# Starting a second attention stage's first projections inside the last rounds of the first

**Profile.** The page is one execution under the profiler, slowest core; times in us unless marked ns, Lnnn a source line. Parts: engine busy times, 40 slices in busy tenths (PEclk is TensorE's granted clock), DMA queues, the critical chain, the costliest instruction groups (busy, mean ns, idle before and its releaser), DMA issues. The chain is left out here.

```text
span 4447.4 us, 129633 instructions
## 1 busy us (share of the span) xinstructions
PE 4117.1 (93%) x46216; PEld 3379.9 (76%) x46216; DVE 3535.0 (79%) x13895; ACT 3140.3 (71%) x6279; POOL 2886.3 (65%) x4576
## 2 busy tenths in 40 slices
PE   8999999999999969999999987999999997999999
PEld 6777777777777757777777766778878876999998
DVE  7999999999999959999989885777777774555555
ACT  5777777777777748888888875777777775444443
POOL 4777777777777647777777765676776762444444
PEclk8999999999999989999999998999999998999999
DMA  5444444444444447677676746888889872222221
GB/s 138 121 126 124 121 127 121 124 127 120 125 126 122 112 99 167 159 167 171 164 168 162 169 121 161 191 195 197 192 195 196 193 175 88 72 72 72 72 72 53
DMA packets 1082953, 608.79 MB, mean 137 GB/s; under 512 B 64664, under 2 KB 1082056, under 8 KB 1082312
## 3 DMA queue, kind: packets, MB, share of 16 engines
q1 hardware_dynamic: 1071896, 595.70, 55.0%
q10 hardware_dynamic: 10416, 4.80, 0.5%
HBM read 175.66 MB, written 117.54 MB: 66 GB/s over the span
## 5 line engine op out<-in xcount | busy, mean ns | idle before, releaser
L1016 ACT ACTIVATE mha_probs<-mha_bank 128x512 f32<-128x512 f32 x1024 | 610.8, 600 | 295.5 <-DVE mha_bank L1187 161.0
L1172 DVE CUSTOM_DVE_ANT_0 l_junk<-l_bank,mask 128x256 bf16<-128x256 f32 x2048 | 776.0, 417 | 35.3 <-PE l_bank L848 19.8
L1016 ACT ACTIVATE l_probs<-l_bank 128x512 f32<-128x512 f32 x1024 | 600.2, 593 | 160.5 <-DVE l_bank L1187 149.8
L1187 DVE TENSOR_TENSOR l_bank<-l_bank,mask0t 128x512 f32<-128x512 f32 x832 | 572.7, 688 | 6.3 <-PE l_bank L880 3.9
L1172 DVE CUSTOM_DVE_ANT_0 mha_junk<-mha_bank,mask 128x128 bf16<-128x128 f32 x2048 | 462.1, 284 | 31.3 <-PE mha_bank L848 30.9
L848 PE MATMUL mha_bank<-mha_stack 96*128 96x128 bf16 (+1 forms) x4096 | 357.7, 221 | 84.8 <-DVE mha_max_parts L1172 50.3
L1590 ACT ACTIVATE ffn_hidden<-ffn_h,ffn_b_s 128x512 f32<-128x512 f32 x256 | 176.3, 689 | 356.0 <-PE ffn_h L1537 345.1
L1320 POOL TENSOR_TENSOR mha_yproj<-mha_yproj,mha_parts 128x512 f32<-128x512 f32 x252 | 293.0, 1163 | 195.1 <-ACT mha_parts L989 191.3
L880 PE MATMUL mha_bank<-mha_stack 99*128 99x128 bf16 (+1 forms) x4096 | 397.5, 221 | 17.8 <-DMA mha_stack<-mha_max_rows 12.1
L1187 DVE TENSOR_TENSOR mha_bank<-mha_bank,mask1t 128x512 f32<-128x512 f32 x512 | 354.8, 693 | 71.0 <-PE mha_bank L880 66.5
L880 PE MATMUL l_bank<-l_stack 99*128 99x128 bf16 x4096 | 402.4, 220 | 7.4 <-ACT l_probs L1016 3.4
(11 more groups left out here) (201 smaller groups left out, 11360.4 us busy)
## 6 DMA issues: line engine op xcount, KB each, us to landing
mha_stack<-mha_parts SPq DMA_DIRECT2D x1536, 128.0 KB, 3.5
l_stack<-l_parts SPq DMA_DIRECT2D x1024, 64.0 KB
l_stack<-l_parts SPq DMA_DIRECT2D x256, 128.0 KB
rows_o<-mha_resid SPq DMA_DIRECT2D x64, 512.0 KB, 3.5
cols_o<-mha_y_t SPq DMA_DIRECT2D x128, 256.0 KB, 3.0
l_x_pad<-in_x SPq DMA_DIRECT2D x64, 256.0 KB, 3.4
l_c_pad<-in_ctx SPq DMA_DIRECT2D x64, 256.0 KB, 3.1
l_resid<-in_x_t SPq DMA_DIRECT2D x64, 256.0 KB, 3.0
```

The costliest lines, as they stand in the source:

```text
L1016: nc.scalar.activation(probs[:, i % RING, :], tbank[i % 2][:, :], ACT.Exp).then_inc(att_exp, 1)
L1172: ins = nc.vector.tensor_tensor_reduce(out=junk[:, i % 2, cols], in0=sbank[i % 2][:, cols], in1=mask, scale=1.0, scalar=LOWEST, op0=ALU.ad ...
L1187: nc.vector.tensor_tensor(bank_, bank_, mask.unsqueeze(1).to_broadcast([P, 4, P]), ALU.add).then_inc(att_masked, 1)
```

**Starting point.**

| what | value |
|---|---|
| time, median of 3 runs | 4445.45 us (4444.32 to 4449.31) |
| profiled execution: its own time | 4449.19 us |
| profiled execution: span | 4447.4 us |
| PE busy | 4117.1 us (93%) |
| DVE busy | 3535.0 us (79%) |
| ScalarE (ACT) busy | 3140.3 us (71%) |
| GpSimd (POOL) busy | 2886.3 us (65%) |
| mean granted TensorE clock | 0.983 |

**Computes.**

```python
# first stage (8 heads, grouped convolutions over the feature axis, causal mask)
qh, kh, vh = gconv(x, wq), gconv(ctx, wk), gconv(ctx, wv)
o = softmax(qh.T @ kh / sqrt(8) - 1e9 * mask) @ vh
x = layernorm(o + x.T) * gamma + beta
# second stage (16 heads of depth 16), q = k = v = x
logits = (x @ wq + bq) @ (x @ wk + bk).T / 4 + mask1 * -1e9
out1 = layernorm(x + (softmax(logits) @ (x @ wv + bv)) @ wo + bo)
# third stage: the same with keys and values from ctx, queries from out1; then
# out2 -> relu(out2 @ w1 + b1) @ w2 + b2 -> layernorm
```

**Patch.** While the first stage plays its last full round and its drain, the second stage's rounds -3 and -2 are interleaved with it (`overlap=2`); in the drain all engines but TensorE run them three slots later (`lag=3`). The tiles that these rounds write (`xin`, `x_rounded`, `yproj`, `parts0`) are allocated beside the first stage's tiles; the rest is allocated after it. The PSUM banks become one set for all attention stages, and the second stage swaps its work and score banks. Round -1 begins the second block: its first fills are issued there, one side of the first half by ScalarE's queue and the other fills by SyncE's. The bias setup at the end of the first stage moves from behind the drain into its slots 8 and 11. The second stage's 64 warm-up matmuls go. Rounding of the second unit moves to the start of round -1.

```diff
-def play(nc, eng, n, before, program, begun, ahead):
+def play(nc, eng, n, before, program, started, ahead, overlap, ahead_starts, lag):
     start, slots = program
-    if not begun:
+    if not started:
         start()
     def body(t):
-        if ahead is not None and t.number() == n - 2:
+        if ahead is not None and ahead_starts and t.number() == n + 1 - overlap:
             ahead[0]()
-        if ahead is not None and t.number() >= n - 2:
-            for _ in itertools.zip_longest(slots(t), ahead[1](Unit(-2, 1).plus(t.number() - n + 2))):
+        if ahead is not None and t.number() >= n + 1 - overlap:
+            later = range(lag if t.number() == n else 0)
+            for _ in itertools.zip_longest(slots(t), itertools.chain(
+                    later, ahead[1](Unit(-2, 1).plus(t.number() - n - 1 + overlap)))):
                 pass
...
+    c["shared"].update(xin=sb_mid("mha_xin", [P, 2, 2, TOK]), x_rounded=sb_mid("mha_x_rounded", [P, 2, 2, TOK], F32R),
+                       yproj=sb_mid("mha_yproj", [P, 2, TOK]), parts0=sb_mid("mha_parts0", [P, 4, 3, TOK], BF16))
...
-    if phase == 2:
+    if phase == 1:
         work, sbank = sbank, work
...
+    def fill_side(eng, u, half, side):
...
+        wait(eng, split_done, projected(u, GROUPS * (side + 1) - 1))
+        for s, part, sides in FILLS:
+            if sides[-1] == side:
+                eng.dma_start(stack[s:STACK:len(SLOTS), u.par, side_of(sides), tokens],
+                             parts[u.par][:, GROUPS * sides[0]:GROUPS * (sides[-1] + 1), part, tokens]
+                             ).then_inc(stack_in[u.par][half], 16)
...
+            if phase == 1 and t.number() == -1:
+                fill_side(sp, t.plus(1), 0, 0)
+                fill_stack(t.plus(1), 1)
+                fill_ones(0, 1)
...
+            if phase == 1 and t.number() == -3:
+                load(t.plus(3), 0)
+                load(t.plus(4), 0)
+            elif exists(t.plus(3), N) and (phase != 1 or t.number() != -2):
...
         def start():
-            if phase == 1:
-                pe.wait_ge(c["weights_in"][name], 16 * 4)
-                pe.wait_ge(c["next_w_lo"], len(w_parts))
...
-                for n in range(WARM_UP):
+                for n in range(WARM_UP if conv else 0):
...
+                    if u.number() == 0 and phase == 1:
+                        pe.wait_ge(c["next_w_lo"], len(w_parts))
+                        pe.wait_ge(stage0["score_max"], c["stage0_scores"])
...
+                if conv and t.number() == N and slot == 8:
+                    pe.wait_ge(att_exp, CHUNKS * N)
+                    c["setup"]["turn_bias"](pe, tbank[0])
                 yield
-            if conv and t.number() == N:
-                pe.wait_ge(score_max, CHUNKS * N)
-                c["setup"]["turn_bias"](pe, sbank[0])
...
+            if phase == 1 and t.number() == -1:
+                fill_side(act, t.plus(1), 0, 1)
+                round_x(t.plus(2))
...
+                if conv and t.number() == N and slot == 11:
+                    c["setup"]["add_bias"](dve, tbank[0])
                 yield
-            if conv and t.number() == N:
-                c["setup"]["add_bias"](dve, sbank[0])
...
-            if phase == 1 and t.number() == -3:
+            if phase == 1 and t.number() == -1:
                 for s in c["signals"][0].values():
                     pool.sem_clear(s)
+                rest_of_x(t.plus(2))
...
-                run(nc, attention(nc, top, l0, c, io, 0))
-            c["shared"] = {}
-            second, third = (attention(nc, top, mid, c, io, phase) for phase in (1, 2))
-            run(nc, second, ahead=third)
-            run(nc, third, begun=True)
+                first = attention(nc, top, l0, c, io, 0)
+                second = attention(nc, top, mid, c, io, 1)
+                run(nc, first, ahead=second, overlap=2, lag=3)
+            second["allocate"]()
+            third = attention(nc, top, mid, c, io, 2)
+            run(nc, second, before=1, ahead=third, overlap=3, ahead_starts=True)
+            run(nc, third, before=0, started=True)
```

More of the change, by code:

```diff
@@ L141, in wait, with iterations @@
     eng.wait_ge(sem, value)
-def iterations(nc, eng, n, before, after, body, begun=False):
-    for t in range(0 if begun else -before, n + after):
+def iterations(nc, eng, n, before, after, body):
+    for t in range(-before, n + after):
         body(Unit(t // 2, t % 2))
-def play(nc, eng, n, before, program, begun, ahead):
+def play(nc, eng, n, before, program, started, ahead, overlap, ahead_starts, lag):
     start, slots = program
-    if not begun:
+    if not started:
         start()
     def body(t):
-        if ahead is not None and t.number() == n - 2:
+        if ahead is not None and ahead_starts and t.number() == n + 1 - overlap:
             ahead[0]()
-        if ahead is not None and t.number() >= n - 2:
-            for _ in itertools.zip_longest(slots(t), ahead[1](Unit(-2, 1).plus(t.number() - n + 2))):
+        if ahead is not None and t.number() >= n + 1 - overlap:
+            later = range(lag if t.number() == n else 0)
+            for _ in itertools.zip_longest(slots(t), itertools.chain(
+                    later, ahead[1](Unit(-2, 1).plus(t.number() - n - 1 + overlap)))):
                 pass
@@ L166, in body @@
                 pass
-    iterations(nc, eng, n, before, 1, body, begun)
+    iterations(nc, eng, n, before, 1, body)
 class WorkBanks:
@@ L446, in attention @@
     signals = c["signals"][phase % 2]
-    stage1 = c["signals"][1]
+    stage0, stage1 = c["signals"]
     def sem(n):
@@ L488, in x_part @@
         return xin[:, half, :, :].bitcast(F32R) if part else x_rounded[:, half, :, :]
-    resid = sb("resid", [P, 2, TILES * W])
     yproj = sb("yproj", [P, 2, TOK])
[L492 to L503, removed]
-    if phase == 2:
[L505 to L519, removed]
+    parts = [sb("parts0", [P, HALVES, 3, TOK], BF16)]
+    resid = stack = vals = junk = units_row = max_parts = max_rows = probs = heads_out = recips = None
@@ new lines, in attention, with allocate @@
+    merged = merged_t_parts = merged_t = z = stats = moments = rstd = shift = y = y_t = None
+    def allocate():
+        nonlocal resid, stack, vals, junk, units_row, max_parts, max_rows, probs, heads_out, recips
+        nonlocal merged, merged_t_parts, merged_t, z, stats, moments, rstd, shift, y, y_t
+        parts.append(sb("parts1", [P, HALVES, 3, TOK], BF16))
+        resid = sb("resid", [P, 2, TILES * W])
+        stack = sb("stack", [P, 2, 2 * H, TOK], BF16)
+        vals = sb("vals", [P, 2, TILES, H, D + 1])
+        if phase != 2:
+            junk = sb("junk", [P, 2, 512], BF16)
+        units_row = own("units_row", [3, 2 if phase == 2 else 1, TOK if conv else P], BF16)
+        max_parts = sb("max_parts", [P, TILES, 3, H])
+        max_rows = sb("max_rows", [3 * H, 2 * P], BF16)
+        probs = sb("probs", [P, RING, 512])
+        heads_out = sb("heads_out", [P, 2, QUADS * P])
+        recips = sb("recips", [P, H])
+        merged = sb("merged", [P, 2, H * D])
+        if phase == 2:
+            merged_t_parts = sb("merged_t_parts", [P, 2, 2, P], F32R)
+        else:
+            merged_t = sb("merged_t", [P, 2, P])
+        z = sb("z", [P, 2, W])
+        stats = sb("stats", [P, 2, 6])
+        moments = sb("moments", [P, 2, 2])
+        rstd = sb("rstd", [P, 2, 1])
+        shift = sb("shift", [P, 2, 1])
+        y = sb("y", [P, 2, TILES, W])[:, :, :, :] if conv else resid[:, :, :].rearrange("p a (b d) -> p a b d", b=TILES)
+        y_t = sb("y_t", [P, 2 if conv else 1, TILES * W])
@@ L520, in attention @@
+    if phase != 1:
+        allocate()
+    bank = c["banks"]
     work, sbank, tbank, pvbank, fbank = bank[0:2], bank[2:4], bank[4:6], bank[6], bank[7]
-    if phase == 2:
+    if phase == 1:
         work, sbank = sbank, work
@@ L647, in projected @@
         return HALVES * u.u + i + 1
+    def fill_side(eng, u, half, side):
+        tokens = slice(2 * half * P, 2 * (half + 1) * P)
+        if side == 0:
+            wait(eng, att_mm, CHUNKS * (u.u - 2) + 8 * (half + 1) if u.number() not in (0, 1) else 0)
+            if phase == 2:
+                eng.dma_start(stack[STACK:SCORED, u.par, side_of((1,)), tokens],
+                             mask2_units[u.u][:, tokens].unsqueeze(1).to_broadcast([3, H, 2 * P])
+                             ).then_inc(stack_in[u.par][half], 16)
[4 more added lines that the diff above has]
+                             parts[u.par][:, GROUPS * sides[0]:GROUPS * (sides[-1] + 1), part, tokens]
+                             ).then_inc(stack_in[u.par][half], 16)
     def sync_program(sp):
@@ L660, in load @@
                     wait(sp, work_mm, work_count(u.plus(-1), "project", GROUPS - 1))
-            elif n == 0 and exists(u.plus(-2), N):
+            if phase == 1 and u.number() in (0, 1):
+                for p in range(2):
```

(69 more changed lines are left out.)

**Outcome.** The kernel needs nearly the same time, 0.27% less.

| | before | after |
|---|---|---|
| time, median of 13 runs beside each other | 4448.49 us (4443.17 to 4451.91) | 4436.54 us (4431.18 to 4439.88) |
| profiled execution: span | 4447.4 us | 4436.3 us |
| last values products of the first stage to the seam | 11.58 us | 19.97 us |
| seam to first score of the second stage | 27.92 us | 10.53 us |

The ratio is 0.9973 with a 95% interval of 0.9965 to 0.9981: 8.4 to 15.6 us faster. The seam is the first DMA of the second block.

A forecast was written before the change was run, and what follows sets the result against it. Latency, with no engine full, was taken to bound the kernel at the seam between the first two attention stages. Saving 18.4 us behind it and losing 6 us in the drain nets 12.4 us: 4433 us, range 4426 to 4440.

The forecast's parts named there:

- Behind the seam: From seam to the second stage's first score only the fills stand: 9.5 us instead of 27.9, 18.4 us saved.
- the pace of the moved bytes: First fills behind the seam: 8 us if moved bytes set it, against 4 us with both queues at full pace.
- The 1.5 us allowed for landing: Behind the seam: 1.5 us for the first fills to land, on top of 8 us, before the first score.
- the second unit's rounding and projection: Second stage, behind the seam: they follow the seam as before and move with it.
- The drain: End of the first stage: part of the saving is paid back, the last split ending 6 us behind the old seam.
- the chain from there to the last split: In the drain, behind the last normalisation: 10.6 us of the four projections' 14.3 us remain, ending near 1594.2.
- the cost of the added work in the last full round: First stage, ahead of the drain's end: no delay counted; the last normalisation stays at 1583.65.
- The sum: Whole kernel: 18.4 us saved behind the seam, less 6 us in the drain, a net gain of 12.4 us.
- The other side: Drain delays seam 12 us more, second unit's round sets pace: no gain, 4449 us; within 0.2% 0.20, slower 0.06.

The follow-up runs named there:

- rounding earlier: Changed kernel, but the first unit's rounding on ScalarE and subtraction on GpSimd in slot 6 of the first stage's last full round instead of slot 15: 4436.29 us.

**Why the forecast of the time held, and which of its terms did not.**

**The main cause.** The changed kernel is faster because the loads, rounding, projections and splits of the second stage's first unit are done while the first stage drains, and no longer stand one behind the other behind the seam, the first DMA of the second block. In the traces the way from the seam to the second stage's first score shrank from 27.92 to 10.53 us. With this lead-in, the warm-up and the second unit's early rounding put back behind the seam, and the bias setup and the shared fills left as changed, the kernel took 4449.85 us against 4447.44 us of the kernel before (ratio 1.0005, interval 0.9995 to 1.0014): nothing was left of the gain. Some 4.3 us of that run's time are put down to the order of its first fills; an estimate from these figures (4449.85 - 4447.44 - 4.3, against a gain of 11.95) leaves some 10 of the 12 us to what was put back. The warm-up among it was off the path: in the trace before it ended at 1594.95, and the first projection at 1595.63 waited for GpSimd's subtraction.

**Behind the seam: 9.5 us forecast, 10.53 measured.** The forecast took the pace of the moved bytes as the limit for the first fills, not that of their issue on two queues. That was right: ScalarE had issued its six 4.95 us behind the seam and SyncE, with 18 in 13.00 us, its first six no later, and the first score came another 5.6 us behind that. With all fills on SyncE's queue it came 9.97 us behind the seam, 170 GB/s against 173. As it stands, the part of the change that shares the fills with ScalarE's queue brings nothing. The 1.5 us allowed for landing came from no row: in this stretch of the traces no fill landed sooner than 2.4 us behind its issue. The forecast also let the second unit's rounding and projection move with the seam as before. But ScalarE now issues fills first, so that rounding came 4.1 us earlier, measured from the last values products, where the first score came 9.0 us earlier; its first projection matmuls were done only 0.30 us ahead of the first score.

**The drain: 6 us later forecast, 8.4 measured. This step failed.** The forecast let ScalarE take up the first projection behind the last normalisation, as it does, and gave the chain from there to the last split 10.6 us; it took 10.7 (1587.19 to 1597.89). But it left that normalisation where it was before. In the changed kernel GpSimd's 2.35 us subtraction for the new unit comes ahead of the variance of the last tile but one in program order, and the drain's chain of statistics waits for it: from the first stage's last values products (probabilities times values) to the last normalisation it is 8.58 us instead of 6.35. With the subtraction done twice it was 10.86 us and the seam came another 2.27 us later. The term that was mis-sized is the cost of the added work in the last full round, taken as none, at 2.2 us.

**The sum: 12.4 us forecast, 11.95 measured by the medians, 9.0 us at the first score by the traces.** So the agreement is closer than the terms are, and that is luck. Where the other 3 us come from is open. Whole executions of one kernel spread over some 9 us. The two profiled executions lie 11.1 us apart: 9.0 us are won up to the first score, 1.4 us were lost ahead of the last values products (1578.21 against 1576.81), 1.4 us are won between the first score and the third stage's last row store (2082.2 us against 2083.6), and 2.1 us behind it. These 2.1 us lie in the feed-forward block, whose code is the same: from the issue of that store to the end it takes 747.5 us in the profiled execution before and 745.4 us in the one after, but also 747.6 us with all fills on one queue (4435.6 - 3688.02), so the change does not by itself bring the shorter course. Whether it makes it likelier is not shown.

**The other side.** The forecast's way to no gain, a drain 12 us longer still, did not come: TensorE's projections ran in its idle time of the drain, and the last stores of the first stage were issued 10.2 us behind the last values products (1588.38) instead of 7.9 (1584.74): 2.2 us later, no more than the subtraction accounts for.

**What to carry to other kernels.**

At a seam between two stages, count the latency from the last store to the first useful matmul, and move what does not need the last results ahead of it; here it paid although it lengthened the drain by 8.4 us for 17.4 us saved behind it. Work added to an engine with idle time is not free when it stands ahead of a link of the drain's chain in that engine's program order: look for the chain's next instruction on that engine, not for its busy share. Before sharing transfers between two queues, see whether bytes or issue set their pace.

**What the runs showed of the hardware.**

With the first fills on two queues the DMA engines' busy share was 1.02, with one queue 0.68, for nearly the same 173 and 170 GB/s: the single packets took longer, and a higher share was no higher pace.

The start of the feed-forward block takes one of two courses. After a pause of PE of some 3 us the granted clock falls to about half, near its lower level of 1.2 GHz, for a while, or it does not. The busy time of this stretch, before and after:

```profile
3729.89:3735.89 6.00, 4.52 (x21) 4.52 (x22) 3.85 (x4) 2.35 (x5) 0.00 (x0) 0.54 0.05 15
```

```profile
3720.92:3726.92 6.00, 4.05 (x29) 3.88 (x30) 4.33 (x4) 2.83 (x5) 0.00 (x0) 1.00 0.02 5
```

In these 6 us PE issues 21 matmuls at a clock of 0.54, or 29 at 1.00. From the issue of the third stage's last row store to the end, the six profiled executions of this study took 747.5, 747.5 and 747.6 us (before, lead-in behind the seam, fills on one queue) or 745.4, 745.8 and 745.4 us (changed, rounding earlier, subtraction twice), and nothing between. In the three longer ones the clock of the same 6 us, which begin 30 us behind that issue, was 0.54, 0.55 and 0.56, in the three shorter ones 1.00. The length of PE's pause does not tell the courses apart: 2.96, 2.83 and 3.04 us where the clock fell, 2.83, 2.82 and 3.12 us where it did not.
